# Graph transformer layer on one core: row tiles and first weight steps interleaved, 16-bit places, unit columns by partition, route products two steps later

### What is the reference?

```python
xn = layernorm(x)
# graph attention
z  = einsum('ni,hif->nhf', xn, W)                  # (625, 4, 256)
el = einsum('nhf,hf->nh', z, a_l); er = einsum('nhf,hf->nh', z, a_r)
e  = leaky_relu(el[src] + er[dst], 0.2)            # softmax over the edges of each dst
gnn = segment_sum(alpha[:, :, None] * z[src], dst)
# linear attention: q, k, v = xn @ w_qkv; q = elu(q) + 1; k = elu(k) + 1
mix = ((q @ (k^T v)) / (q . sum k)) @ w_o
x = x + gnn + mix
# feed-forward: weight to -1, 0, 1; rows to 8 bits
w_scale = mean(abs(weight)); i_scale = max(abs(xn2)) / 127
x = x + (round(xn2 / i_scale) @ q_weight.T) * w_scale * i_scale + bias
```

### What was edited?

Loads: weights 0 and 1 are issued ahead of row tile 1, and 2 and 3 ahead of tile 2, where all four stood ahead of tile 4. TensorE, ScalarE and VectorE go through the tiles one by one, so that `first_steps(t - 1)` follows the transposes of tile t; `first_steps(0)` waits for each weight unit by itself. The warm-up matmuls on zeros go from 6 to 30. Low parts of weight units 4 to 7 are made before, inside and behind the placing. The places (`upto`, `place`) are int16; the sum over 15 buckets is a tree of four additions. The columns of the units are one fused operation with one unit per partition, turned into a row by a TensorE product. Route products go two steps further back; the last ones follow the fourth step of the second z pass. ScalarE's z split and the weight low parts between the one-hots are moved. Dropped from the diff below are semaphore declarations and context.

```diff
-        upto = at("upto", [P, 1 + NB * ET], f32, AREA + 4800)
-        place = at("place", [P, NB, ET], f32, AREA + 9632)
+        upto = at("upto", [P, 2 + NB * ET], i16, AREA + 4800)[:, 1:]
+        place = at("place", [P, NB, ET], i16, AREA + 9632)
...
-        unit_b = at("unit_b", [P, UPAD, NB], f32, AREA + 19776)
-        unit_t = at("unit_t", [P, 4, UPAD], f32, AREA + 23136)
+        base_t = at("base_t", [P, NB, TWO], i16, AREA + 19776)
+        hops = at("hops", [P, NB], f32, AREA + 19840)
+        passed = at("passed", [P, NB], f32, AREA + 19904)
+        unit_no, unit_at_p = at("unit_no", [P, 1], f32, AREA + 19968), at("unit_at_p", [P, 1], f32, AREA + 20000)
...
-            return ps[:, (5, 3, 1)[t % 3] + b, :].rearrange("p (c q) -> p c q", q=128)[:, :, :P]
+            return ps[:, (5, 3)[t % 2] + b, :].rearrange("p (c q) -> p c q", q=128)[:, :, :P]
...
-                if t == NT - 1:
-                    for s in range(QUAD):
+                if 1 <= t <= 2:
+                    for s in range(2 * t - 2, 2 * t):
                         sp.dma_start(w_raw[:, s, :], weights[s]).then_inc(raw_in[s], 16)
...
+            pool.iota(unit_no[:], [[0, 1]], base=0, channel_multiplier=1,
+                      allow_small_or_imprecise_dtypes=True).then_inc(consts, 1)
+            pool.memset(hops[:, 0:NB - 1:2], float(SPART)).then_inc(consts, 1)
+            pool.memset(hops[:, 1:NB - 1:2], float(512 - SPART)).then_inc(consts, 1)
+            pool.memset(hops[:, NB - 1:NB], 0.0).then_inc(consts, 1)
...
-            root(0)
-            row(0)
-            root(1)
-            row(1)
-            split_rows(0)
-            root(2)
-            for s in range(QUAD):
+            def first_hi(s):
                 act.wait_ge(raw_in[s], 16)
                 hi_unit(s)
+            root(0)
+            first_hi(0)
+            first_hi(1)
+            row(0)
+            split_rows(0)
+            root(1)
+            first_hi(2)
+            first_hi(3)
+            row(1)
+            root(2)
+            split_rows(1)
+            row(2)
             root(3)
-            row(2)
-            split_rows(1)
+            split_rows(2)
+            row(3)
             root(4)
-            row(3)
-            split_rows(2)
+            split_rows(3)
             row(4)
-            split_rows(3)
             split_rows(4)
-            for u in range(QUAD):
+            for u in range(2):
...
-                if k == QUAD - 1:
-                    for u in range(QUAD, 2 * QUAD):
+                if k < QUAD:
+                    for u in ((2,), (3,), (4, 5), (6, 7))[k]:
...
-            act.wait_ge(route_used, NROUTE)
-            split_z(0, tmp)
-            step_split(1, 0, 3)
-            abs_of(NU - 2)
-            abs_of(NU - 1)
-            for k in range(1, KT - 1):
+            for k in range(KT - 1):
+                if k == QUAD:
+                    act.wait_ge(route_used, NROUTE)
+                    split_z(0, tmp)
                 step_split(1, k, 2 + (k // QUAD + 1))
+                if k == 0:
+                    abs_of(NU - 2)
+                    abs_of(NU - 1)
...
-                dve.tensor_tensor(b[6], b[5], b[3], ALU.add).then_inc(ranked, 1)
+                dve.tensor_tensor(base_t[:], b[5].rearrange("p (b o) -> p b o", o=1).broadcast_to([P, NB, TWO]),
+                                  b[3].rearrange("p (b o) -> p b o", o=1).broadcast_to([P, NB, TWO]),
+                                  ALU.add).then_inc(ranked, 1)
                 dve.wait_ge(ranked, 7)
-                dve.tensor_tensor(place[:], upto[:, 1:].rearrange("p (b e) -> p b e", e=ET),
-                                  bucket[:, 6, :].rearrange("p (b o) -> p b o", o=1).broadcast_to([P, NB, ET]),
+                dve.tensor_tensor(place.rearrange("p b (e t) -> p b e t", t=TWO),
+                                  upto[:, 1:].rearrange("p (b e t) -> p b e t", e=ET // TWO, t=TWO),
+                                  base_t.rearrange("p b (o t) -> p b o t", o=1).broadcast_to([P, NB, ET // TWO, TWO]),
                                   ALU.add).then_inc(ranked, 1)
                 dve.wait_ge(ranked, 8)
                 dve.tensor_tensor(place[:], place[:], member.rearrange("p (b e) -> p b e", e=ET),
                                   ALU.mult).then_inc(ranked, 1)
-                dve.wait_ge(ranked, 9)
-                dve.reduce_sum(edge_t[:, 0, :], place.rearrange("p b e -> p e b"), axis=AX.X).then_inc(ranked, 1)
-                dve.wait_ge(ranked, 10)
+            def place_sums():
+                for i, (n, m) in enumerate([(7, 8), (4, 4), (2, 2)]):
+                    dve.wait_ge(ranked, 9 + i)
+                    dve.tensor_tensor(place[:, :n, :], place[:, :n, :], place[:, m:m + n, :], ALU.add).then_inc(ranked, 1)
+                dve.wait_ge(ranked, 12)
+                dve.tensor_tensor(edge_t[:, 0, :], place[:, 0, :], place[:, 1, :], ALU.add).then_inc(ranked, 1)
+                dve.wait_ge(ranked, 13)
                 dve.tensor_scalar(edge_t[:, 1, :], edge_t[:, 0, :], 1.0 / 128, 0.5 / 128 - 0.5, ALU.mult, ALU.add).then_inc(ranked, 1)
-                dve.wait_ge(ranked, 11)
+                dve.wait_ge(ranked, 14)
                 dve.tensor_scalar(edge_c[:], edge_t[:, 1, :], MAGIC, MAGIC, ALU.add, ALU.subtract).then_inc(ranked, 1)
-                dve.wait_ge(ranked, 12)
+                dve.wait_ge(ranked, 15)
                 dve.scalar_tensor_tensor(edge_p[:], edge_c[:], -128.0, edge_t[:, 0, :], ALU.mult, ALU.add).then_inc(ranked, 1)
             def unit_columns():
-                u = [unit_t[:, i, :] for i in range(4)]
-                dve.tensor_tensor(unit_b[:], bucket[:, 2, :].rearrange("p (o b) -> p o b", o=1).broadcast_to([P, UPAD, NB]),
-                                  count_iota[:P, :UPAD, 0:1].broadcast_to([P, UPAD, NB]), ALU.is_le).then_inc(ranked, 1)
-                dve.wait_ge(ranked, 14)
-                dve.reduce_sum(u[0], unit_b[:], axis=AX.X).then_inc(ranked, 1)
-                dve.wait_ge(ranked, 15)
-                dve.tensor_scalar(u[0], u[0], float(NB - 1), None, ALU.min).then_inc(ranked, 1)
-                dve.wait_ge(ranked, 16)
-                dve.tensor_scalar(u[1], u[0], 0.5, -0.25, ALU.mult, ALU.add).then_inc(ranked, 1)
-                dve.tensor_scalar(u[2], u[0], float(SPART), None, ALU.mult).then_inc(ranked, 1)
-                dve.wait_ge(ranked, 18)
-                dve.tensor_scalar(u[3], u[1], MAGIC, MAGIC, ALU.add, ALU.subtract).then_inc(ranked, 1)
-                dve.wait_ge(ranked, 19)
-                dve.scalar_tensor_tensor(unit_col[:], u[3], float(512 - 2 * SPART), u[2], ALU.mult, ALU.add).then_inc(cols_ready, 1)
+                dve.wait_ge(consts, 10)
+                dve.scalar_tensor_tensor(out=passed[:], in0=bucket[:, 2, :], scalar=unit_no[:], in1=hops[:],
+                                         op0=ALU.is_le, op1=ALU.mult, accum_out=unit_at_p[:]).then_inc(cols_p, 1)
+            def unit_row():
+                dve.wait_ge(cols_ps, 1)
+                dve.tensor_copy(unit_col[:], ps[:1, 6, :UPAD]).then_inc(cols_ready, 1)
...
             statistics(0)
             root(0)
             statistics(1)
+            split_lo(0)
             root(1)
             statistics(2)
+            root(2)
+            split_lo(1)
             statistics(3)
-            root(2)
-            split_lo(0)
+            root(3)
+            split_lo(2)
             statistics(4)
-            root(3)
-            split_lo(1)
             root(4)
-            split_lo(2)
+            split_lo(3)
             row_sums()
-            split_lo(3)
             split_lo(4)
             codes()
+            weight_lo(4)
             places()
+            weight_lo(5)
+            place_sums()
+            unit_columns()
+            weight_lo(6)
+            weight_lo(7)
             dve.wait_ge(row_t, 2 * NT)
             dve.sem_inc(z_used, NT)
             dve.wait_ge(edge, 15)
-            dve.wait_ge(ranked, 13)
+            dve.wait_ge(ranked, 16)
             dve.wait_ge(consts, 6)
-            weight_lo(4)
-            weight_lo(5)
-            route_onehots(0)
-            weight_lo(6)
-            weight_lo(7)
-            for i in range(1, 5):
+            for i in range(3):
                 route_onehots(i)
-            weight_lo(8)
+                if i == 1:
+                    weight_lo(8)
+            unit_row()
+            weight_lo(9)
+            route_onehots(3)
+            route_onehots(4)
+            weight_lo(10)
             route_onehots(5)
+            weight_lo(11)
             route_onehots(6)
-            weight_lo(9)
             route_onehots(7)
-            weight_lo(10)
+            weight_lo(12)
             route_onehots(8)
             route_onehots(9)
-            unit_columns()
-            weight_lo(11)
+            weight_lo(13)
             decode()
...
-            for i in range(3):
-                count_onehots(i)
-            weight_lo(12)
```

(72 more changed lines are left out.)

### What does the profiler show before the change?

How to read it: one execution, slowest core, us unless ns; L and a number is a source line. 1 busy time by engine, 2 the same in 40 slices (tenths; PEclk the granted TensorE clock), 3 DMA queues, 4 the chain that set the end, 5 groups by cost and what they waited for, 6 DMA issues and landing times.

```text
span 435.1 us, 7346 instructions
## 1 busy us (share of the span) xinstructions
PE 407.6 (94%) x2498; PEld 347.1 (80%) x2498; DVE 334.8 (77%) x871; ACT 180.3 (41%) x315; POOL 109.4 (25%) x96
## 2 busy tenths in 40 slices
PE   2589999999999998997999999999999999999997
PEld 1377777797888787876888777999999888888664
DVE  7889999979658799585877998356889567657783
ACT  2664464227446643623356443434443121221361
POOL 3500000000522232121323121266695002222020
PEclk9999999999999999998999999999999999999999
DMA  7924662311221211101211101346655200000034
GB/s 200 261 82 127 195 183 78 99 50 35 70 76 34 65 30 44 50 31 43 72 48 48 49 26 46 96 121 211 217 167 184 71 2 1 2 0 2 0 94 144
DMA packets 19747, 36.47 MB, mean 84 GB/s; under 512 B 2632, under 2 KB 3132, under 8 KB 19718
## 3 DMA queue, kind: packets, MB, share of 16 engines
q1 hardware_dynamic: 17442, 32.05, 25.6%
q10 hardware_dynamic: 2276, 4.05, 3.2%
HBM read 33.54 MB, written 2.56 MB: 83 GB/s over the span
## 4 chain that ended last, share of the span: by engine, by line
PE 72%; DVE 15%; DMA 5%; ACT 4%; issue 2%; SPq 1%; ACTq 0%; DVEq 0%
PE ps L1231 19%; PE ps L1232 18%; PE ps L1233 18%; PE ps L1537 4%; DVE prob L985 3%; DMA x_sb<-in_x 3%; DMA f_raw<-in_ffn_weights 2%; PE ps L1349 2%; PE ps L1424 2%; DVE junk_late L880 2%; PE ps L1370 2%; DVE k_sb L953 2%; DVE pt_lo L993 2%; DVE exp_a L983 2%; DVE score L964 1%
## 5 line engine op out<-in xcount | busy, mean ns | idle before, releaser
L349 POOL TENSOR_TENSOR w_lo<-w_raw,w_hi 128x512 fp32r<-128x512 f32 x36 | 50.6, 1411 | 222.0 <-ACT w_hi L390 222.0
L1231 PE MATMUL ps<-w_hi,act_hi 128*125 128x512 f32 x240 | 98.6, 411 | 1.0 <-ACT counts L493 0.7
L1232 PE MATMUL ps<-w_lo,act_hi 128*125 128x512 f32 x240 | 95.7, 399 | 0.0
L1233 PE MATMUL ps<-w_hi,act_lo 128*125 128x512 f32 x240 | 95.5, 398 | 0.0
L390 ACT ACTIVATE w_hi<-w_raw 128x512 fp32r<-128x512 f32 x52 | 32.7, 632 | 57.7 <-PE ps L1233 56.3
L1231 PEld LDWEIGHTS ps<-w_hi,act_hi 128*125 128x125 f32 x240 | 45.4, 189 | 11.3 <-issue 1.2
L1233 PEld LDWEIGHTS ps<-w_hi,act_lo 128*125 128x125 f32 x240 | 45.0, 188 | 11.7
L1232 PEld LDWEIGHTS ps<-w_lo,act_hi 128*125 128x125 f32 x240 | 45.2, 188 | 9.8
L1231 PE MATMUL ps<-act_hi,w_hi 128*128 128x312 f32 (+1 forms) x128 | 39.7, 310 | 0.0
L1232 PE MATMUL ps<-act_lo,w_hi 128*128 128x312 f32 (+1 forms) x128 | 39.1, 306 | 0.0
L1233 PE MATMUL ps<-act_hi,w_lo 128*128 128x312 f32 (+1 forms) x128 | 39.1, 306 | 0.0
(11 more groups left out here) (201 smaller groups left out, 850.9 us busy)
## 6 DMA issues: line engine op xcount, KB each, us to landing
w_raw<-in_weights SPq DMA_DIRECT2D x80, 256.0 KB, 2.8
f_raw<-in_ffn_weights SPq DMA_DIRECT2D x18, 256.0 KB, 3.4
f_raw<-in_ffn_weights ACTq DMA_DIRECT2D x14, 256.0 KB, 2.9
x_sb<-in_x SPq DMA_DIRECT2D x5, 448.0 KB
out<-x_sb SPq DMA_DIRECT2D x9, 224.0 KB
alr_first<-in_a_lr SPq DMA_DIRECT2D x1, 448.0 KB
bias_sb<-in_bias SPq DMA_DIRECT2D x1, 448.0 KB
x_sb<-in_x SPq DMA_DIRECT2D x5, 52.0 KB
```

Of the source, the lines that this page charges most:

```text
L349: pool.tensor_tensor(w_lo[:, s, :], w_raw[:, s, :], w_hi[:, s, :].bitcast(f32), ALU.subtract).then_inc(w_ready, 1)
L1231: pe.matmul(dst, a[0], b[0], start=first, stop=False)
L1232: pe.matmul(dst, a[0], b[1], start=False, stop=False)
L1233: return pe.matmul(dst, a[1], b[0], start=False, stop=last)
```

### How long did it take before?

| | before |
|---|---|
| timed runs (device us) | 435.67, 437.44, 436.71; median 436.71 |
| profiled execution, from the first to the last instruction | 435.1 us, mean granted TensorE clock 0.996 |
| TensorE matmul / weight load busy | 407.6 us (94%) / 347.1 us (80%) |
| VectorE busy | 334.8 us (77%) |
| ScalarE / GpSimd busy | 180.3 us (41%) / 109.4 us (25%) |
| chain that ended last | TensorE 72%, VectorE 15%, DMA 5%, ScalarE 4%, issue 2% |
| 0 to 20 us | TensorE busy 2.82 and 5.64 us of each 10; DMA share 0.76 and 1.05 |
| 30 to 110 us | TensorE busy 9.3 to 10.0 of each 10; VectorE 7.5 to 10.0 |

### What happened to the run time?

Run time went up by 1.7%.

The changed kernel took 442.4 us (median of 4 runs, 441.15 to 444.61) beside 436.19 us for the kernel before (median of 4 runs, 433.5 to 437.44): a ratio of 1.0168, 95% interval 1.0131 to 1.0206. It is slower, by about 6 us; 433.6 us was forecast. The profiled execution of the changed kernel is the fastest of its four.

What follows compares the result with a forecast made beforehand. Taken as TensorE-bound nearly everywhere. Decode to diagonals: +2.4 - 1.3 - 2.9 = -1.8, about -2.5 with small waits; about 3 us of the 6 us lead kept: 436.7 - 3 = 433.7; predicted 433.6 us, range 430.8 to 437.0.

Steps and rivals of the forecast that it cites:

- The early lead: First stage, weight steps during the loads: TensorE starts near 13 us, stage ends near 36 instead of 41.8, about 6 us ahead.
- TensorE keeps its lead into the second pass: From the first stage into the second z pass: the lead of about 6 us was carried over to the fourth step.
- Decode of the slots at 68.5 us: VectorE behind the route products, after the second pass's fourth step: decode starts near 68.5 us, against 66.09 before, +2.4.
- The freed VectorE time: VectorE ahead of its wait for decode: 16-bit places and cheaper unit columns free time there, off the path.
- Less work and no slot wait behind decode: VectorE from decode on: 1.3 us less weight work and the 2.86 us slot wait gone.
- The dots as they were: VectorE's dots ahead of the diagonals: no term in the forecast, so no change in their time.
- TensorE's wait for the diagonals: Ahead of the 20 row matmuls: TensorE, 6 us ahead, waits for diagonals near 105 us and keeps about 3 us.
- The prediction's own case for the slower side: Early gaps keep the clock low, lead only 2 us: decode near 72.5, diagonals near 109, about 438 us; slower had chance 0.11.

### Why was the prediction wrong?

The main cause of the slowdown, 442.4 us against 436.2: the change made VectorE's late chain (decode of the slots, count one-hots, dots, diagonals) depend on TensorE's progress in the second z pass, while TensorE's new lead was lost just ahead of that pass to a late ScalarE. The diagonals came at 111.70 us instead of 107.27, where about 105 was forecast. TensorE's two waits that the change brought, of 3.40 and 4.62 us, were each followed by matmuls at the 1.2 GHz level (granted clock 0.51 from 54 to 57 us, 0.50 from 112.7 to 117.3). Moving two of ScalarE's absolute sums behind its copies and four more a step later, the last route products one step forward, and GpSimd's subtractions behind the dots, all together, turned a ratio of 1.0168 into 0.9927 (432.4 us). Filling the two waits with matmuls on zeros, with no other order changed, gave 438.4 us, 4.0 less than the changed kernel. In the profiles, 3.05 of the 6.55 us that the 20 row matmuls behind the diagonals had come late were gone; so the clock is about half of the loss up to there, and the late chain what is left.

Point by point:

- **The early lead: right.** The forecast had the first stage end near 36 us instead of 41.8. The step behind it in fact began at 34.97 us, and in the changed kernel's profile the first tile's matmuls started 0.23 us apart from 13.18 us on: the gaps during the loads cost no clock there. In other runs they did: with the route products earlier alone the mean granted clock of the first 40 us was 0.96. The forecast took starts 0.43 us apart at 24.91 us, before the change, for the 1.2 GHz level; it is the pace that says so, as the granted clock of that profile reads 1.00 from 24 to 30 us.
- **"TensorE keeps its lead into the second pass": wrong, and this is the step that failed first.** The lead was taken over as 6 us without asking whether ScalarE was ahead as well. Before, ScalarE began copying the first pass out of PSUM at 58.19 us and TensorE waited 0.28 us: the two were level. ScalarE's sums wait for one load each (3.1 us from issue to landing in the median, with two buffers). TensorE was through with its weight matmuls of the pass 7.9 us earlier (49.78 instead of 57.67), but the copies moved by only 5.2, to 53.02. TensorE waited 3.40 us and then ran at 0.43 us a matmul until about 57 us. Its lead four steps later was 2.7 us (74.40 to 71.66). With only ScalarE's sums moved later the wait was 0.6 us and the kernel took 439.0 us.
- **Decode of the slots at 68.5 us: wrong by 4.3 us, by the step before.** That decode would hang on TensorE's fourth step of the second pass was foreseen; that step was late, and decode began at 72.79 us (66.09 before) after 4.84 us of idle time. The freed VectorE time (the two place operations fell from 1.41 us each to 0.79 and 0.78, the column computation from about 3 us to a few tenths) went into such waits; the engine's busy time fell by 4.9 us and the kernel did not get faster. With ScalarE's sums later and decode tied to the fifth step the kernel took 441.2 us; with decode tied to the third step and nothing else changed no gain can be seen (443.0), since VectorE then waited 2.22 us for the ternary scale from the same late TensorE, an operation that the change had moved ahead of the last three one-hot batches.
- **Less work and no slot wait behind decode: right.** 4.2 us were forecast for it; the time from decode to the end of the count one-hots shrank by 4.42 us, from 30.63 to 26.21.
- **The dots as they were: wrong by 2.15 us.** The forecast had no term for VectorE and GpSimd meeting. Moved against each other, the last two dots fell on GpSimd's first subtractions for the k weights (108.11 us) and took 1.53 and 1.47 us instead of 0.42. Before, the same subtractions ran beside a later operation, which took 2.05 us where it took 0.97 after the change, and nothing waited for that one. With GpSimd held back and nothing else changed they took 0.42 us again and the kernel 439.5 us. In three other runs without that hold (ScalarE's sums later; route products earlier; waits filled) one dot took 1.48 us and the subtraction behind it 1.62 or 1.63 instead of 0.69. The Trainium skill, "SBUF — State Buffer", section "SBUF: two separate sides", says that a VectorE operation with two SBUF inputs and a GpSimd operation that reads SBUF exclude each other on a shared port pair, for the whole instruction. A dot has two such inputs, and this case's trace agrees: 1.53 us beside GpSimd's subtraction, 0.42 us without it.
- **TensorE's wait for the diagonals: foreseen, but its price was not.** The forecast had a wait at the price of its length and nothing for the matmuls behind it. It was 4.62 us long, and the 20 matmuls behind it took 4.56 us instead of 2.38, with the granted clock at 0.50. The mean granted clock over the profiled execution fell from 0.996 to 0.988; with the waits filled it was 1.000. The Trainium skill, "TensorE: Matmul & The Clock Gate", section "What's actually happening", describes a gate that sets the array's clock by how busy it has been of late; the trace agrees, with starts 0.43 us apart right behind a wait of 3.40 us and 0.23 us with that wait filled. Not each wait brought it: behind one of 2.86 us near 205 us the changed kernel's 20 matmuls took 2.45 us, where in the kernel before, behind 2.85 us, they took 3.47.

The prediction's own case for the slower side had decode near 72.5 us and the diagonals near 109, for 438 us. Decode came out so, but through ScalarE and not through the gaps in the loads, and the dots and the slow row matmuls added another 4.3 us by the end of those matmuls.

Left open: how much the earlier route products add beside the other two edits, and what decides where slow-clock stretches fall later in the kernel. In the profile with the routes earlier alone the granted clock was 0.83 from 200 to 210 us, where the changed kernel's has 1.00. Times of one kernel go with it: with the three edits together, the three runs at a mean clock of 0.988 took 433.8 to 435.4 us and the two at 0.999 and 1.000 took 430.5 and 430.8.

### What carries over to other kernels?

When an engine is moved forward, look in the profile of before for engines that it waits for by a few tenths of a microsecond: they may be level with it, and then the lead is cut to what they can follow. Look also at which operations of GpSimd and VectorE the shift brings side by side. If work is hung on a later step of the bottleneck engine to relieve another one, price it with that step's real time after the change, and list what else in the relieved engine's order waits for the same engine. Price a wait of TensorE of some microseconds at its length and, as a second term that may or may not come, the difference between the two clock levels in the rows behind it; filling it with matmuls on zeros is a cheap test of the second part.

### What was not expected of the hardware?

- The clock behind the waits weighed about as much as the late chain: keeping TensorE busy through them returned 4.0 us, with their dependencies unchanged, and 3.05 of the 6.55 us lost up to the end of the 20 row matmuls. Not all of the 4.0 us need be part of the 6.2 us, since the added matmuls also stood ahead of a 2.9 us wait near 200 us that the kernel before has too, with the lower clock behind it (granted clock 0.86 from 200 to 210 us).
- Shifting two engines by a few microseconds against each other made single VectorE operations more than three times as long (0.42 to 1.53 us), with no change to either operation.
- An int16 addition of 125x1200 elements took 0.79 us where the float32 one took 1.41, and the product with float16 fell from 1.41 to 0.78.
